# A decoder layer with a graph network: minima subtracted ahead of turning, sums by a ones operand, own rows weighed in natural layout, attention tail reordered

## What was changed

- The row minimum is applied before the turning, in place in `al`, as (minimum - score): most of it on VectorE, one half of some units on ScalarE (`ACT_SHIFTS`). The exponential is then taken by ScalarE while it copies the turned unit from PSUM to `aT`, one instruction of 512 columns.
- The sums no longer come from the exponential. In the first layer a second set of matmuls with a ones operand gives them, already spread over the output's rows; VectorE takes the reciprocal of those 256 columns. In the own layer the features get a 33rd column of ones a head.
- The own layer weighs with the turned unit as the stationary operand, so rows come out as rows; the turnings back and their fillers go, x1 is added by VectorE, and statistics and norm read SBUF.
- In attention's tail the first tile's sums are turned and divided before the graph's node scores, and the second tile's division stands behind the first tile's norm and mask. Some fillers change in number.

```diff
@@ -25,7 +25,7 @@
-ACT_UNITS = (1, 3, 5, 7, 11)
+ACT_SHIFTS = ((2, 1), (3, 1), (4, 1), (5, 1), (6, 1), (7, 1), (10, 1), (11, 1))
@@ -36,7 +36,7 @@
-WARM_SPLIT, WARM_SPREAD, WARM_OWN, WARM_LAST_OWN, WARM_BACK, WARM_FFN = 2, 6, 4, 1, 2, 9
+WARM_SPLIT, WARM_SPREAD, WARM_OWN, WARM_LAST_OWN, WARM_FFN = 2, 6, 2, 1, 12
@@ -171,10 +171,11 @@
-feat = sb("feat", [P, 2, NT, GH, GO])
+feat0 = sb("feat0", [P, NT, GH, GO])
+feat1 = sb("feat1", [P, NT, GH, GO + 1])
...
-gsum = sb("gsum", [P, 3, GH])
+grec = sb("grec", [P, GH])
@@ -212,19 +213,17 @@
-def by_act(n):
-    return n in ACT_UNITS
-def copied_before(n):
-    mine = sum(1 for m in range(n + 1) if by_act(m) == by_act(n))
-    return S["aT_act" if by_act(n) else "aT_dve"], mine
+def by_act(n, r):
+    return (n, r) in ACT_SHIFTS
+def shifts_until(n, act):
+    return sum(1 for m in range(n + 1) for r in range(2) if by_act(m, r) == act)
...
-last_bank = 3
-self_bank, weighed_bank, spread_bank, back_bank = (4, 6), (4, 5), (7, 6), (1, 2)
+self_bank, weighed_bank = (4, 6), (4, 5)
@@ -313,6 +312,7 @@
+    pool.memset(feat1[:, :, :, GO:GO + 1], 1.0)
@@ -362,8 +362,8 @@
     def features(layer, t0, t1, bank):
-        act.activation(feat[:, layer, t0:t1, :, :],
-                       PS[:, bank, t0 * D:t1 * D].rearrange("p (t h o) -> p t h o", h=GH, o=GO),
+        target = feat1[:, t0:t1, :, 0:GO] if layer else feat0[:, t0:t1, :, :]
+        act.activation(target, PS[:, bank, t0 * D:t1 * D].rearrange("p (t h o) -> p t h o", h=GH, o=GO),
@@ -377,31 +377,23 @@
+    def shift(n):
+        for r in range(2):
+            if by_act(n, r):
+                act.wait_ge(S["v_masked"], n + 1)
+                a = al[:, n % UNITS, r, :]
+                act.activation(a, a, ACT.Identity, scale=-1.0, bias=gmin[:, n, r:r + 1]).then_inc(S["shifted_act"], 1)
     def exps(n):
-        act.wait_ge(S["v_masked"], n + 1)
-        for r in range(2):
-            a = al[:, n % UNITS, r, :]
-            h = n % OWN_UNITS * 2 + r
-            ins = act.activation(a, a, ACT.Exp, scale=-1.0, bias=gmin[:, n, r:r + 1],
-                                 accum_out=gsum[:, n // OWN_UNITS, h:h + 1])
-        ins.then_inc(S["alpha_ready"], 1)
-    def turned_weights(n):
...
-                       ACT.Copy).then_inc(S["aT_act"], 1)
+                       ACT.Exp).then_inc(S["alpha_ready"], 1)
     def elu_exp(i):
...
-    def spread_reciprocals(quad):
-        act.wait_ge(S["own_gsum"], quad + 1)
-        act.activation(gy[:, NT, quad * P:(quad + 1) * P], PS[:, spread_bank[quad], 0:P], ACT.Copy).then_inc(S["own_rec"], 1)
-    def spread_reciprocals_of(i):
-        act.wait_ge(S["gsum_ps"], i + 1)
-        act.activation(gy[:, i, :], PS[:, 6, 0:D], ACT.Copy).then_inc(S["recip_ready"], 1)
@@ -449,9 +441,12 @@
+        shift(n)
...
+        if n:
+            exps(n - 1)
@@ -460,16 +455,8 @@
-        if n == 7:
-            elu_exp(0)
-        if n == 6:
-            spread_reciprocals_of(0)
-        exps(n)
-        if n and by_act(n - 1):
-            turned_weights(n - 1)
-    if by_act(UNITS - 1):
-        turned_weights(UNITS - 1)
-    spread_reciprocals_of(1)
+    exps(UNITS - 1)
+    elu_exp(0)
@@ -477,18 +464,16 @@
-    for pair in range(3):
+    for pair in range(OWN_UNITS):
...
-    exps(UNITS)
-    leaky_scores(3, own_bank[3], 1)
-    for n in range(UNITS + 1, UNITS + OWN_UNITS):
-        exps(n)
-    act.wait_ge(S["aT_ps"], UNITS + OWN_UNITS)
-    act.activation(aT[:, OWN_UNITS - 1, 0:2, :], PS[:, 1, 0:2 * P].rearrange("p (a c) -> p a c", c=P),
-                   ACT.Copy).then_inc(S["aT_act"], 1)
-    spread_reciprocals(0)
+    act.wait_ge(S["feat_ps"], 3)
+    features(1, 1, NT, 2)
+    for n in range(UNITS, UNITS + OWN_UNITS):
+        shift(n)
+        if n > UNITS:
+            exps(n - 1)
+    exps(UNITS + OWN_UNITS - 1)
...
-    spread_reciprocals(1)
@@ -686,24 +671,27 @@
     def turn_weights(n):
+        pe.wait_ge(S["shifted_dve"], shifts_until(n, False))
+        if by_act(n, 1):
+            pe.wait_ge(S["shifted_act"], shifts_until(n, True))
+        if n >= 2:
+            pe.wait_ge(S["alpha_ready"], n - 1)
+        for a in range(4):
+            mm = pe.transpose(PS[:, n % 2, a * P:(a + 1) * P], al[:, n % UNITS, a // 2, a % 2 * P:(a % 2 + 1) * P], ident)
+        mm.then_inc(S["aT_ps"], 1)
+    def weigh_features(n, bank):
...
-        if n >= 2:
-            pe.wait_ge(*copied_before(n - 2))
-        for a in range(4):
-            bank = last_bank if n == UNITS + OWN_UNITS - 1 and a >= 2 else n % 2
-            mm = pe.transpose(PS[:, bank, a * P:(a + 1) * P], al[:, n % UNITS, a // 2, a % 2 * P:(a % 2 + 1) * P], ident)
-        mm.then_inc(S["aT_ps"], 1)
-    def weigh_features(n, layer, bank):
-        pe.wait_ge(*copied_before(n - 1))
-        pe.wait_ge(*copied_before(n))
...
-            for j in range(QUAD):
-                mm = pe.matmul(PS[j * GO:(j + 1) * GO, bank, quad * P:(quad + 1) * P], feat[:, layer, k, quad * QUAD + j, :],
-                               aT[:, (n - 1 + j // 2) % UNITS, 2 * (j % 2) + k, :], start=(k == 0), stop=(k == NT - 1),
-                               skip_group_check=True)
+            for summed in range(2):
+                for j in range(QUAD):
+                    c0 = summed * D + quad * P
+                    mm = pe.matmul(PS[j * GO:(j + 1) * GO, bank, c0:c0 + P],
+                                   ones[:, 0:GO] if summed else feat0[:, k, quad * QUAD + j, :],
+                                   aT[:, n - 1 + j // 2, 2 * (j % 2) + k, :], start=(k == 0 and summed == 0), stop=(k == NT - 1),
+                                   skip_group_check=True)
@@ -764,31 +752,31 @@
+    pe.wait_ge(S["sums_copied"], 1)
+    turn_sums(0, range(4)).then_inc(S["sums_ps"], 1)
...
-    pe.wait_ge(S["sums_copied"], 1)
-    turn_sums(0, range(4)).then_inc(S["sums_ps"], 1)
...
+    pe.wait_ge(S["exp_done"], 5)
+    turn_attended(0)
+    pe.wait_ge(S["masked"], 4)
+    weigh_values(1, 1)
...
-    pe.wait_ge(S["masked"], 4)
-    weigh_values(1, 1)
-    pe.wait_ge(S["exp_done"], 5)
-    turn_attended(0)
...
-    spread(1, first_bank[1], 0)
...
+    spread(1, first_bank[1], 0)
@@ -796,7 +784,6 @@
-    keep_warm(WARM_DIVIDE, 7)
@@ -806,14 +793,6 @@
-    def spread_sums(i):
-        pe.wait_ge(S["grec_ready"], i + 1)
-        for quad in range(GH // QUAD):
-            mm = pe.matmul(PS[:, 6, quad * P:(quad + 1) * P], gy[:, i, quad * P:(quad + 1) * P], ident, start=True, stop=True,
-                           skip_group_check=True)
-        mm.then_inc(S["gsum_ps"], 1)
@@ -831,22 +810,18 @@
-    def weigh_own(quad):
-        pe.wait_ge(*copied_before(UNITS + 2 * quad))
-        pe.wait_ge(*copied_before(UNITS + 2 * quad + 1))
-        for k in range(NT):
-            for j in range(QUAD):
-                mm = pe.matmul(PS[j * GO:(j + 1) * GO, weighed_bank[quad], 0:P], feat[:, 1, k, quad * QUAD + j, :],
-                               aT[:, 2 * quad + j // 2, 2 * (j % 2) + k, :], start=(k == 0), stop=(k == NT - 1),
-                               skip_group_check=True)
-        mm.then_inc(S["own_pv"], 1)
-    def spread_own(quad):
-        pe.wait_ge(S["own_grec"], quad + 1)
-        pe.matmul(PS[:, spread_bank[quad], 0:P], gy[:, NT, quad * P:(quad + 1) * P], ident, start=True, stop=True,
-                  skip_group_check=True).then_inc(S["own_gsum"], 1)
+    def weigh_own(pair):
+        pe.wait_ge(S["alpha_ready"], UNITS + pair + 1)
+        quad = pair // 2
+        for r in range(2):
+            h = 2 * pair + r
+            c0 = h % QUAD * (GO + 1)
+            for k in range(NT):
+                mm = pe.matmul(PS[:, weighed_bank[quad], c0:c0 + GO + 1], aT[:, pair, 2 * r + k, :], feat1[:, k, h, :],
+                               start=(h % QUAD == 0 and k == 0), stop=(k == NT - 1), skip_group_check=True)
+        if pair % 2:
+            mm.then_inc(S["own_pv"], 1)
@@ -859,29 +834,27 @@
+    pe.wait_ge(S["z_leaky"], OWN_UNITS)
...
-    keep_warm(WARM_UNIT, 3)
+    second_folds()
...
-    second_folds()
...
-    weigh_features(1, 0, 4)
+    weigh_features(1, 4)
...
-    pe.wait_ge(S["fold1_ready"], 1)
-    spread_sums(0)
-    weigh_features(3, 0, 4)
+    weigh_features(3, 4)
...
-    weigh_features(5, 0, 5)
+    weigh_features(5, 5)
+    turn_weights(7)
...
+    weigh_features(7, 5)
+    pe.wait_ge(S["fold1_ready"], 1)
...
-    turn_weights(7)
-    spread_sums(1)
-    weigh_features(7, 0, 5)
@@ -900,25 +873,14 @@
-    keep_warm(WARM_LAST_OWN, 5)
-    turn_weights(UNITS + 2)
...
+    turn_weights(UNITS + 2)
+    weigh_own(1)
...
-    spread_own(0)
-    spread_own(1)
-    pe.wait_ge(S["last_aT_dve"], 1)
-    weigh_own(1)
-    for k in range(KD):
-        pe.matmul(PS[:, back_bank[k], 0:P], ident, x1own[:, 0, k * P:(k + 1) * P], start=True, stop=False,
-                  skip_group_check=True)
-    keep_warm(WARM_BACK, 3)
-    for k in range(KD):
-        pe.wait_ge(S["gT_ready"], k + 1)
```

(131 more changed lines are left out.)

## The program it belongs to

```python
def gat_layer(x, adj, W, a_self, a_neigh, b):      # 8 heads, 32 wide
    feat = einsum('nf,hfo->hno', x, W)
    e = leaky_relu(self_score[:, :, None] + neigh_score[:, None, :], 0.2)
    e = e + -1e10 * (1.0 - adj)[None]
    alpha = softmax(e, axis=-1)
    out = einsum('hnm,hmo->hno', alpha, feat) + b[:, None, :]
    return elu(out.transpose(1, 0, 2).reshape(N, 256))
x1 = layernorm(x + attention(x))
h  = gat_layer(gat_layer(ctx, x1, W0, ...), x1, W1, ...)
x2 = layernorm(x1 + h)
out = layernorm(x2 + experts(x2))                  # 16 experts, top 4, and a shared one
```

## Baseline

| | |
|---|---|
| time, median of 3 runs | 111.82 us (111.7 to 111.96) |
| profiled execution, its own time | 111.99 us |
| its span (slowest core, core 1; cores 108.7 to 110.3) | 110.3 us |
| granted TensorE clock, mean by core | 0.99 to 1.00 |
| busy: TensorE, VectorE, ScalarE, GpSimd | 102.0, 72.0, 61.7, 11.1 us |
| first graph layer, first minimum to its last ELU | 37.8 to 53.6 us |
| own layer, first leaky score to its variance step | 55.8 to 67.4 us |
| norm, router, experts to the end | 67.5 to 110.3 us |

### Its profile

One profiled execution on the slowest core, in us unless ns is written; L12 is line 12 of the kernel. 1 busy time (PEld: TensorE's weight loads), 2 busy tenths in 40 slices (PEclk: granted clock), 3 DMA queues, 4 the chain that ended last, 5 costly groups with the idle time before them and its releaser, 6 DMA issues.

```text
span 110.3 us, 2136 instructions; the slowest of 8 cores (108.7 to 110.3 us)
## 1 busy us (share of the span) xinstructions
PE 102.0 (92%) x811; PEld 73.9 (67%) x811; DVE 72.0 (65%) x196; ACT 61.7 (56%) x149; POOL 11.1 (10%) x26
## 2 busy tenths in 40 slices
PE   6999999979979999898999899999999999999940
PEld 2343677668656566566674664767999999999820
DVE  3202956885536889986878875589997595842231
ACT  3412135477756999993779740497677465026110
POOL 7000000038812020000000001200000000000000
PEclk9999999999999999999999999999999999999997
DMA  2989849989999999970000000000000000000001
GB/s 62 191 227 268 209 91 392 253 253 309 318 324 352 346 387 318 354 281 0 6 0 0 0 6 0 0 0 0 0 3 0 6 0 0 0 0 0 0 0 48
DMA packets 4143, 13.79 MB, mean 125 GB/s; under 512 B 869, under 2 KB 2405, under 8 KB 4006
## 3 DMA queue, kind: packets, MB, share of 16 engines
q1 hardware_dynamic: 3846, 13.14, 38.7%
q10 hardware_dynamic: 288, 0.52, 2.1%
HBM read 13.53 MB, written 0.13 MB: 124 GB/s over the span
## 4 chain that ended last, share of the span: by engine, by line
PE 69%; DVE 14%; ACT 11%; issue 2%; POOL 1%; DVEq 0%; ACTq 0%
PE PS L946 13%; PE PS L962 11%; PE PS L535 7%; ACT work L385 5%; PE PS L544 3%; PE PS L628 3%; PE PS L619 3%; PE PS L582 3%; PE PS L694 3%; PE PS L955 3%; ACT work L376 3%; PE PS L684 2%; PE PS L666 2%; PE PS L611 2%; PE PS L564 2%
## 5 line engine op out<-in xcount | busy, mean ns | idle before, releaser
L946 PE MATMUL PS<-w,spare 128*128 128x352 f32 x96 | 18.3, 337 | 0.2 <-DVE w L1031 0.2
L946 PEld LDWEIGHTS PS<-w,spare 128*128 128x128 f32 x96 | 15.7, 188 | 0.9 <-issue 0.4
L535 PE MATMUL PS<-const-bfloat16-1.0 128*128 128x512 bf16 x45 | 14.7, 455 | 0.8 <-PEq L1375 0.8
L962 PE MATMUL PS<-probs,work 128*128 128x256 f32 (+1 forms) x56 | 13.3, 381 | 0.0
L385 ACT ACTIVATE work<-work,gmin 128x256 f32<-128x256 f32 x24 | 12.0, 511 | 0.2
L376 ACT ACTIVATE work<-PS,self 128x256 f32<-128x256 f32 x24 | 9.2, 489 | 3.4 <-PE PS L602 3.4
L962 PEld LDWEIGHTS PS<-probs,work 128*128 128x128 f32 (+1 forms) x56 | 10.2, 190 | 1.4 <-issue 0.3
L1267 DVE SCALAR_TENSOR_TENSOR slots<-gy,comb,PS 128x176 f32<-128x176 f32 x20 | 7.1, 395 | 5.8 <-PE PS L946 5.8
L1080 DVE CUSTOM_DVE_ANT_0 work<-work,mk 128x256 f32<-128x256 f32 x24 | 9.0, 421 | 1.4 <-ACT work L376 1.4
L535 PEld LDWEIGHTS PS<-const-bfloat16-1.0 128*128 128x128 bf16 x45 | 4.9, 114 | 6.6 <-issue 4.7
L1015 DVE TENSOR_REDUCE slots<-PS 128x4 f32<-128x1024 f32 (+1 forms) x6 | 7.2, 1223 | 2.9 <-PE PS L619 2.9
(11 more groups left out here) (191 smaller groups left out, 174.7 us busy)
## 6 DMA issues: line engine op xcount, KB each, us to landing
probs<-in_wdown SPq DMA_DIRECT2D x1, 3584.0 KB, 15.9
wg_sb<-in_wgate SPq DMA_DIRECT2D x2, 1760.0 KB, 14.6
wu_sb<-in_wup SPq DMA_DIRECT2D x2, 1760.0 KB, 20.3
wqkv_sb<-in_wqkv ACTq DMA_DIRECT2D x2, 256.0 KB, 4.1
gw<-in_gatw SPq DMA_DIRECT2D x1, 371.0 KB, 7.6
xT_sb<-in_xT SPq DMA_DIRECT2D x2, 128.0 KB, 4.4
wqkv_sb<-in_wqkv SPq DMA_DIRECT2D x1, 256.0 KB, 6.7
wo_sb<-in_wo SPq DMA_DIRECT2D x4, 64.0 KB, 5.5
```

Source lines behind the costliest of these rows:

```text
L535: pe.matmul(PS[:, bank, 0:cols], warm[:, 0:P], warm[:, 0:cols], start=True, stop=True, skip_group_check=True)
L946: mm = pe.matmul(PS[:, bank + c % 2, 0:CH], a, b, start=(n == 0), stop=(n == len(terms) - 1))
L962: mm = pe.matmul(PS[:, 4, 0:D], hidT[0:n, i, :], wd_sb[0:n, i, :], start=False, stop=(i == NHT - 1), skip_group_check=True)
```

## A guess before measuring

The prediction took per-unit work of ScalarE and VectorE to bound both graph layers. Its sum was 111.8 - 1.6 (own layer) - 0.2 (normalisation) + 0 (first layer) = 110.0, with small waits 110.2 us, range 109.1 to 111.4.

## On the chip

New time over old: 1.043, so slower.

The changed kernel is slower: 116.43 us (116.2 to 117.1) against 111.84 us, a ratio of 1.043 (95% interval 1.040 to 1.046).

A forecast was written before the change was run, and what follows sets the result against it.

The forecast's parts named there:

- the wide reciprocal (about 0.4 us, twice): First graph layer, attention tail: two wide reciprocals at about 0.4 us each, eating the first minimum's earlier start with tile 1's mask.
- strongest way to the other side: First layer: doubled weighings queue ahead of the next turnings, TensorE becomes the limit, 2 us later, 112.3 us; slower 0.08.
- 1.6 us off the path: Own layer: last turning near 62.1 us, variance step at about 65.7 instead of 67.28 us, saving 1.6 us.
- zero give or take 0.5 us: First layer: earlier first minimum eaten by mask and reciprocals, pace passing from ScalarE to VectorE and TensorE; no net change.
- not 0.6: First layer: the reordered attention tail lets the first minimum start perhaps 0.6 us earlier.
- where I had 2.2: First layer: doubled weighing, two turnings and a filler cost TensorE about 2.2 us a pair of units, as much as VectorE.
- the 0.2 us forecast for it: Behind the own layer's variance step: normalisation reads SBUF instead of PSUM, saving about 0.2 us more.

## Looking back

### Why the prediction was wrong

Forecast were 110.2 us (109.1 to 111.4) and "faster"; it took 116.4 us, 1.043 times the time before. The "own layer" is the second graph layer, and the "variance step" ends its path. The table has the median of the eight cores of one profiled execution each, in us from its start (stages before the experts, so the experts' clock does not enter).

| kernel | ELU of the second tile starts | variance step of the own layer | cores with a halved clock between 54 and 66 us |
|---|---|---|---|
| before | 52.9 | 67.0 | 0 of 8 |
| changed | 54.3 | 71.1 | 8 of 8 |
| changed, nine fillers in the hole | 54.3 | 68.3 | 0 of 8 |
| before, one wide reciprocal added | 54.6 | 71.3 | 8 of 8 |
| changed, copies for the wide reciprocals, three fillers | 52.9 | 66.8 | 0 of 8 |

**Main cause.** VectorE's reciprocal of 256 columns takes 1.75 us. The second one stands on the path from the last weighing to the second tile's ELU, so it delays the own layer by 1.4 us (54.3 against 52.9); TensorE stands idle for 2.0 us meanwhile; and behind the hole its granted clock is at half for 3.5 to 7 us, on every core, which costs another 2.8 us (71.1 against 68.3 with the hole filled). Filling the hole alone, with nine filler matmuls on TensorE, brought the time from 116.4 to 113.2 and 113.8 us, and putting that one reciprocal into the old kernel brought it from 111.8 to 116.8 us.

**The step that failed first: "the wide reciprocal (about 0.4 us, twice)".** I costed it like a copy or a product of that shape; each takes 1.75 us. The rows to cost it by were in the old trace: 0.17 us at 4 columns, 0.20 us at 8, 0.25 us at 16, which gives an estimate of 1.8 to 1.9 us at 256. The Trainium skill, "VectorE: DVE Perf Modes", section "First, the fixed hardware budget", states that VectorE's pipe runs a reciprocal as an iterative divide with a repeat count of 8. The trace agrees in that the reciprocal is dearer than a copy of the same 256 columns, by a factor of 4.2 (1.75 against 0.42 us). The change had moved 8 reciprocals a row, then spread by TensorE, to 256 a row.

**What the forecast lacked altogether: the clock.** Its strongest way to the other side was that doubled weighings make TensorE the limit of the first layer (112.3 us); that was neither what made the kernel slower nor the size. The hole was at hand in the kernel's own order of work: TensorE had nothing to do between the first tile's self scores and the second tile's node scores, so VectorE time added ahead of the latter becomes idle time of TensorE. In the old kernel that idle time went from 0.18 to 1.97 us when the one reciprocal was added.

**The step that failed second: "1.6 us off the path" in the own layer.** It is 0.2 us: with the clock kept, the second tile's ELU to the variance step takes 14.0 us, before 14.2 us. I put a narrow weighing at 0.5 us and let VectorE set the pace, with the last turning near 62.1 us. With the turned unit as the stationary operand a weighing has 8 weight loads of 128 x 128, each with a matmul of 33 columns, and takes 0.81 us. Turning and weighing, 1.28 us a unit, became TensorE's pace: with copies for the reciprocals and the hole filled, VectorE's last shift ended at 61.2 us and ScalarE's at 61.8 us, but the last turning started at 62.8 us (core 0), and two weighings stood behind it. Doing three of the weighings twice on top of that added 2.6 us, which shows it. So the copies, spreads and turnings back went off the path, and the weighings took their place. That it is the weight loads that fill a weighing is my reading and not shown by a run: 32 loads are busy for 3.9 us, 0.12 us each, and so are their 32 matmuls.

**What held.** The first layer was put at zero give or take 0.5 us, with 0.4 us for each reciprocal: with copies in their place the second tile's ELU starts at 52.9 us with the small hole filled and at 53.3 us without (before: 52.9). The shifts (0.3 us) and doubled weighings (1.07 us) were sized rightly. But zero came out of two larger terms that I had both too small. The reordered attention tail let the first minimum start 2.0 us earlier, not 0.6 (35.1 against 37.1 us on core 2). Apart from the reciprocals, all of it was given back. From 41.3 to 48.5 us the chain of waits on that core is TensorE's turnings and doubled weighings, 2.36 us a pair of units where I had 2.2, and the last turning starts 1.5 us earlier than before (47.8 against 49.4). The rest goes behind it: the last weighing takes 1.08 us against 0.68 us, and VectorE comes to its sums only 0.8 us after it (50.26 to 51.07 us), since the first tile's ELU, which waits for ScalarE, and x1's mask stand ahead of them; before, that mask was done when the last weighing began. The rival mechanism of the forecast, TensorE as the first layer's limit, was at work, then, and took part of what the reordering had gained. The norm reading SBUF takes 0.41 us where it took 0.54 us, and from the variance step to the end it is 42.7 us against 42.8 us: of the 0.2 us forecast for it, 0.1 us is seen.

With the hole filled by nine fillers the changed kernel took 113.2 and 113.8 us where 112.2 us was the most I had expected. In the profiled execution its variance step came 1.3 us later than before and its slowest core's span was 1.2 us longer (111.5 against 110.3), which agrees; my expectation had started from the forecast's gain in the own layer, which isn't there.

### What to carry to other kernels

Cost an instruction by rows of its own operation at two sizes, not by another operation of its shape: a reciprocal's price per column was four times a copy's. Where an engine off the path hands over to TensorE, look at what TensorE has queued for that time; a hole there was paid twice here, as waiting (1.4 us) and as the clock behind it (2.8 us), and nine filler matmuls in the hole took back the second part, though the kernel stayed 1.6% slower than the old one. When a product is turned round so that the big tile is the stationary operand, count its weight loads: eight loads with 33 moving columns each took 0.81 us here, not 0.5 us.

### What the runs showed that I had not expected

- At that one place the clock went with the size of the hole: 0.2 us (before) left it at 1.00 on 8 of 8 cores; 0.65 us (copies for both reciprocals, or for the second alone) halved it on 4 of 16; 2.0 us (the changed kernel, and the old one with a wide reciprocal) halved it on 16 of 16; filled, on 0 of 16. The four of the 16 were those whose hole ended earliest in their execution (52.6 to 52.9 us, the others 53.4 to 54.2). How much time lay between the hole and the fall differed too (about 1.2 us on core 2 of the changed kernel, 2.4 us on core 0), and so did the length at half clock (3.5 us on core 1, 7 us on core 0). What decides these times is open. The Trainium skill, "TensorE: Matmul & The Clock Gate", section "What's actually happening", has two levels, 1.2 and 2.4 GHz. The traces agree: through these stages the granted clock is 0.50 or 1.00, with values between only where it changes.
- In the kernel with copies for the reciprocals, the small hole filled and the own weighings doubled, four of eight cores (1, 3, 4, 7) fell to 0.50 between 64 and 66 us, although core 3's TensorE shows no idle time from 58 to 66 us. So an idle TensorE is not the only thing that goes ahead of a fall. What it did there was narrow: matmuls of 33 columns behind each weight load; that this is the reason is not shown. Core 3:

```profile
62.00:64.00 2.00, 2.00 (x21) 2.00 (x20) 0.00 (x0) 0.65 (x2) 0.00 (x0) 1.00 0.03 8
64.00:66.00 2.00, 2.00 (x14) 2.00 (x14) 0.67 (x3) 0.00 (x0) 0.00 (x0) 0.61 0.00 0
...
68.00:70.00 2.00, 2.00 (x11) 1.91 (x10) 0.00 (x0) 0.00 (x0) 0.00 (x0) 0.50 0.00 0
```

- A third level, 0.81, stood in the experts of all eight cores on one chip, in the changed kernel with copies and the small hole filled; the old kernel took 115.8 to 116.8 us there instead of 111.8, with a mean clock of 0.93 to 0.96 on two to eight cores. The same page of the Trainium skill, section "Seeing it yourself", describes a peak-current limiter that takes a whole die (four cores) to 13/16 of the clock once three of its cores run dense matmuls. 13/16 is 0.8125, and the level in the trace agrees. That it takes the whole die does not: in the changed kernel's profiled execution cores 4 and 5 stood at 0.81 from 80 us on while cores 6 and 7 of the same die stayed at 1.00, and the measurement decides.
